# Second cross-attention layer: the first head group's queries placed by 0/1 products, a bank cleared earlier, and the 0/1 mask written by ScalarE

**Profiler page.** One profiled execution on the slowest core, in us unless ns is written; L12 is line 12 of the kernel. 1 busy time (PEld: TensorE's weight loads), 2 busy tenths in 40 slices (PEclk: granted clock), 3 DMA queues, 4 the chain that ended last, 5 costly groups with the idle time before them and its releaser, 6 DMA issues.

```text
span 1293.8 us, 25302 instructions
## 1 busy us (share of the span) xinstructions
PE 1206.0 (93%) x8907; PEld 626.3 (48%) x8907; DVE 1005.5 (78%) x2237; ACT 880.0 (68%) x1154; POOL 630.0 (49%) x348
## 2 busy tenths in 40 slices
PE   7989899999999999979999869999999999998886
PEld 4656444444454446525555531344444444445443
DVE  3437799999999993259999659889888888893676
ACT  3434467667667767548888365689889898897623
POOL 2236513223371040009888137477777777776600
PEclk9999899999999999989999985799999999998998
DMA  6887696676566411104666778145445354400000
GB/s 200 282 261 238 188 202 157 139 187 149 136 147 124 91 15 68 42 0 150 223 218 209 189 210 172 26 75 100 83 85 99 71 98 89 78 1 26 1 1 16
DMA packets 98926, 156.82 MB, mean 121 GB/s; under 512 B 9552, under 2 KB 56400, under 8 KB 98304
## 3 DMA queue, kind: packets, MB, share of 16 engines
q1 hardware_dynamic: 95600, 147.65, 46.2%
q10 hardware_dynamic: 3216, 7.71, 2.0%
HBM read 112.37 MB, written 42.95 MB: 120 GB/s over the span
## 4 chain that ended last, share of the span: by engine, by line
PE 71%; issue 10%; ACT 8%; DVE 6%; DMA 2%; POOL 2%; SPq 1%; ACTq 0%; POOLq 0%; DVEq 0%
PE PS L634 17%; PE PS L584 17%; PE PS L615 16%; PE PS L313 7%; PE PS L322 4%; ACT Pz L756 3%; ACT Pz L754 1%; PE PS L463 1%; POOL Pz L408 1%; PE PS L608 1%; PE PS L905 1%; ACT PS L1102 1%; DVE Pz L677 1%; ACT Pz L375 1%; DMA k_parts<-Pz 1%
## 5 line engine op out<-in xcount | busy, mean ns | idle before, releaser
L756 ACT ACTIVATE Pz<-PS 128x1024 f32<-128x1024 f32 x488 | 475.2, 1020 | 149.7 <-PE PS L615 146.8
L584 PE MATMUL PS<-Kz,Qz 96*128 96x512 bf16 x1024 | 365.2, 400 | 18.6 <-DMA Qz<-q_parts 7.9
L677 DVE CUSTOM_DVE_ANT_0 Pz<-PS,Tz 128x512 bf16<-128x512 f32 x512 | 329.0, 689 | 50.1 <-PE PS L584 49.7
L774 POOL TENSOR_TENSOR Pz<-Pz 128x1024 int32<-128x1024 int32 x128 | 302.8, 2366 | 121.6 <-ACT Pz L756 121.2
L615 PE MATMUL PS<-Qz,Kz 99*128 99x256 bf16 x2048 | 313.4, 276 | 15.2 <-ACT PS L760 9.5
L674 DVE TENSOR_REDUCE mx<-PS 128x1 f32<-128x512 f32 x448 | 289.8, 687 | 22.6 <-PE PS L584 22.0
L634 PE MATMUL PS<-Pz,Vz 128*17 128x256 f32 x4096 | 274.0, 386 | 2.7 <-POOL Pz L774 2.5
L615 PEld LDWEIGHTS PS<-Qz,Kz 99*128 99x128 bf16 x2048 | 190.2, 98 | 139.8 <-issue 46.1
L584 PEld LDWEIGHTS PS<-Kz,Qz 96*128 96x128 bf16 x1024 | 99.2, 98 | 174.4 <-DVE mx L677 73.6
L634 PEld LDWEIGHTS PS<-Pz,Vz 128*17 128x17 f32 x4096 | 94.7, 97 | 138.2 <-issue 71.4
L1238 POOL TENSOR_SCALAR Tz<-Pz 128x1024 bf16<-128x1024 int32 x16 | 58.0, 3628 | 150.9 <-DMA Pz<-in_mask_pieces 150.9
(11 more groups left out here) (232 smaller groups left out, 1315.9 us busy)
## 6 DMA issues: line engine op xcount, KB each, us to landing
k_parts<-Pz SPq DMA_DIRECT2D x192, 128.0 KB
Kz<-k_parts SPq DMA_DIRECT2D x64, 384.0 KB, 4.8
Kz<-k_parts SPq DMA_DIRECT2D x64, 256.0 KB, 5.6
Vz<-v_ones SPq DMA_DIRECT2D x56, 272.0 KB, 6.1
v_ones<-Pz SPq DMA_DIRECT2D x16, 544.0 KB, 3.9
Kz<-k_parts SPq DMA_DIRECT2D x64, 128.0 KB, 6.0
Pz<-in_mask_pieces SPq DMA_DIRECT2D x16, 512.0 KB, 7.1
Pz<-in_ctxT SPq DMA_DIRECT2D x16, 512.0 KB, 4.3
```

The costliest lines, as they stand in the source:

```text
L584: e.matmul(PS[:, unit_bank(L, k, u) if bank is None else bank, :], Qz[0:ROWS, o:o + 128], Kz[b][0:ROWS, hh, c * CH:c * CH + CH], start=Tru ...
L677: e.tensor_tensor_reduce(junk[:, u % 3, :], ps, masks[:, tt, c * CH:c * CH + CH], 1.0, LOWEST, ALU.add, ALU.max, to).then_inc(sem("at_seen ...
L756: m = e.activation(probs(i), PS[:, 2 * (i % 2):2 * (i % 2) + 2, :].rearrange("p a n -> p (a n)"), ACT.Exp)
L774: e.tensor_tensor(to, to, shown[:, i // 2:i // 2 + 1, :].broadcast_to([128, HG, T]), ALU.mult)\
```

**Starting point.**

| what | value |
|---|---|
| time, median of 3 | 1294.77 us (1293.56 to 1297.86) |
| profiled execution, own time | 1295.67 us |
| its span | 1293.8 us |
| mean granted TensorE clock | 0.958 |
| TensorE busy | 1206.0 us (93%) |
| VectorE busy | 1005.5 us (78%) |
| ScalarE busy | 880.0 us (68%) |
| GpSimd busy | 630.0 us (49%) |

**Task.**

```python
x = x + L0_xattn(_layernorm(x), ctx)       # 16 heads of 16, relative-position bias
x = x + L0_ssm(_layernorm(x))              # conv, selective scan, gate
x = x + L0_ffn(_layernorm(x))              # token mix, squared relu, gate
# second layer, cross-attention
Q = query @ Wq.T + bq ; K = key @ Wk.T + bk ; V = value @ Wv.T + bv
energy = einsum('bhqd,bhkd->bhqk', Q, K) / sqrt(16)
energy = where(mask == 0, -1e20, energy)
x = x + einsum('bhqk,bhkd->bhqd', softmax(energy), V) @ Wo.T + bo
x = x + L1_time_mix(_layernorm(x))
x = x + L1_ffn(_layernorm(x))              # linear layers with weights quantised by 1/mean|w|
```

**Modification.**

- The four heads of the first group no longer come from DRAM. GpSimd builds twelve 128x96 tables of 0 and 1 (`qsel`), and for each head three bf16 products, accumulated in PSUM, put the three parts of the queries into the six row blocks; ScalarE copies the 96x512 result to `Qz`. Heads 0 and 1 are placed ahead of the units, head 2 after unit 3 and head 3 after unit 7.
- VectorE scales and splits the first half of the features alone; the second half is scaled ahead of the units and split after the first step's maxima. Each half is stored for itself, and groups 1 to 3 are loaded later.
- The output-bias products on TensorE stand ahead of the layer norm's transposes, and the additions to x ahead of the queries on VectorE; the value bank is cleared before the second half is scaled.
- The scales of the quantised weights (`wq_pe`, `wq_dve`) are made after unit 12.
- ScalarE, in place of GpSimd, writes the 0/1 mask, after the rows of ones.

```diff
@@ -208,7 +208,7 @@
 
         qf = [tile3(K1, 0, 2, R), tile3(Pz, 2048, 2, R)]
         qr = [tile3(K1, 1024, 2, R), tile3(Pz, 3072, 2, R)]
-        qpart = [[tile3(z, o + 512 * a, 2, R // 2).bitcast(BF16) for a in range(3)] for z, o in ((K1, 2048), (Qf, 0))]
+        qpart = [[tile3(z, o + 512 * a, 2, R // 2).bitcast(BF16) for a in range(3)] for z, o in ((K1, 2048), (Qf, 2560))]
 
 
         bo_row = Pz[:, 8640:8896]
@@ -216,6 +216,7 @@
         masks = Tz[:, 0:2 * S].rearrange("p (t s) -> p t s", t=2)
         maskTs = Tz[:, 2 * S:4 * S].rearrange("p (i t) -> p i t", i=NT)
         pairs = maskTs.rearrange("p (i two) t -> p i two t", two=2)
+        qsel = Tz[:, 22528:22528 + 3 * HG * ROWS].rearrange("p (n r) -> p n r", r=ROWS)
         keepcol = cols[:, 52:54]
         keepcolq = cols[:, 54:56]
         keeprow = Pz[:, 6144:6144 + T]
@@ -488,33 +489,83 @@
                                  start=(c == 0), stop=(c == KC - 1))
                 m.then_inc(sem("q_ps"), 1)
 
-        def q_dve(e, L):
+        def q_dve_first(e):
             for half in range(2):
-                e.wait_ge(sem("q_ps"), 2 * L + half + 1)
-                if L == 0:
-                    mark(e.tensor_copy(qf[L][:, half, :], PS[:, 2 + half, :]))
-                else:
-                    mark(e.scalar_tensor_tensor(out=qf[L][:, half, :].rearrange("p (b t) -> p b t", b=B),
-                                                in0=PS[:, 2 + half, :].rearrange("p (b t) -> p b t", b=B),
-                                                scalar=col(CBQ + half), in1=keepq.unsqueeze(1).broadcast_to([128, B, T]),
-                                                op0=ALU.add, op1=ALU.mult))
+                e.wait_ge(sem("q_ps"), half + 1)
+                mark(e.tensor_copy(qf[0][:, half, :], PS[:, 2 + half, :]))
             settle(e)
-            e.tensor_copy(qpart[L][0], qf[L]).then_inc(sem("q_part"), 1)
-            e.wait_ge(sem("q_part"), 3 * L + 1)
-            link(e, e.tensor_tensor(qr[L], qf[L], qpart[L][0], ALU.subtract))
-            e.tensor_copy(qpart[L][1], qr[L]).then_inc(sem("q_part"), 1)
-            e.wait_ge(sem("q_part"), 3 * L + 2)
-            e.tensor_tensor(qpart[L][2], qr[L], qpart[L][1], ALU.subtract).then_inc(sem("q_part"), 1)
-
-        def q_store(e, L):
+            e.tensor_copy(qpart[0][0], qf[0]).then_inc(sem("q_part"), 1)
+            e.wait_ge(sem("q_part"), 1)
+            link(e, e.tensor_tensor(qr[0], qf[0], qpart[0][0], ALU.subtract))
+            e.tensor_copy(qpart[0][1], qr[0]).then_inc(sem("q_part"), 1)
+            e.wait_ge(sem("q_part"), 2)
+            e.tensor_tensor(qpart[0][2], qr[0], qpart[0][1], ALU.subtract).then_inc(sem("q_part"), 1)
+
+        def q_dve_scaled(e, half):
+
+            e.wait_ge(sem("q_ps"), 2 + half + 1)
+            mark(e.scalar_tensor_tensor(out=qf[1][:, half, :].rearrange("p (b t) -> p b t", b=B),
+                                        in0=PS[:, 2 + half, :].rearrange("p (b t) -> p b t", b=B),
+                                        scalar=col(CBQ + half), in1=keepq.unsqueeze(1).broadcast_to([128, B, T]),
+                                        op0=ALU.add, op1=ALU.mult))
+
+        def q_dve_parts(e, half):
+
+            f, r = qf[1][:, half, :], qr[1][:, half, :]
+            p = [qpart[1][a][:, half, :] for a in range(3)]
+            n = 3 + 3 * half
+            settle(e)
+            e.tensor_copy(p[0], f).then_inc(sem("q_part"), 1)
+            e.wait_ge(sem("q_part"), n + 1)
+            link(e, e.tensor_tensor(r, f, p[0], ALU.subtract))
+            e.tensor_copy(p[1], r).then_inc(sem("q_part"), 1)
+            e.wait_ge(sem("q_part"), n + 2)
+            e.tensor_tensor(p[2], r, p[1], ALU.subtract).then_inc(sem("q_part"), 1)
+
+        QBANK = (0, 1, 2, 0)
+
+        def q_pool_tables(e):
+
+            e.memset(qsel, 0.0).then_inc(sem("c_pool"), 1)
+            e.wait_ge(sem("c_pool"), 4)
+            own = identb[:, 0:HG * DH].rearrange("p (h d) -> p h d", d=DH).unsqueeze(2)
+            for part, (r0, n) in enumerate(((0, 3), (3, 2), (5, 1))):
+                to = qsel.rearrange("p (h a) (r d) -> p h a r d", a=3, d=DH)[:, :, part, r0:r0 + n, :]
+                e.tensor_copy(to, own.broadcast_to([128, HG, n, DH])).then_inc(sem("c_pool"), 1)
+
+        def q_pe_place(e, hh):
+
+            if hh == 0:
+                e.wait_ge(sem("c_pool"), 7)
+            if hh == 3:
+                e.wait_ge(sem("q_loaded0"), 6 * 16 + 24)
             for part in range(3):
-                e.wait_ge(sem("q_part"), 3 * L + part + 1)
-                e.dma_start(q_dram[L][part].rearrange("(h p) r -> p h r", h=2), qpart[L][part])\
+                e.wait_ge(sem("q_part"), 3 + part + 1)
+                m = e.matmul(PS[0:ROWS, QBANK[hh], :], qsel[:, 3 * hh + part, :], qpart[1][part][:, 0, :],
+                             start=(part == 0), stop=(part == 2))
+            m.then_inc(sem("q_ps"), 1)
+
+        def q_act_place(e):
+            for hh in range(HG):
+                e.wait_ge(sem("q_ps"), 4 + hh + 1)
+                e.activation(Qz[0:ROWS, hh * R:hh * R + R], PS[0:ROWS, QBANK[hh], :], ACT.Identity)\
+                    .then_inc(sem("q_loaded0"), 24)
+
+        def q_store_first(e):
+            for part in range(3):
+                e.wait_ge(sem("q_part"), part + 1)
+                e.dma_start(q_dram[0][part].rearrange("(h p) r -> p h r", h=2), qpart[0][part])\
                     .then_inc(sem("q_stored"), 16)
 
+        def q_store_half(e, half):
+            for part in range(3):
+                e.wait_ge(sem("q_part"), 3 + 3 * half + part + 1)
+                e.dma_start(q_dram[1][part].rearrange("(h p) r -> h p r", h=2)[half], qpart[1][part][:, half, :])\
+                    .then_inc(sem("q_stored"), 16)
+
         def q_load(e, L, g):
 
-            e.wait_ge(sem("q_stored"), 3 * 16 * (L + 1))
+            e.wait_ge(sem("q_stored"), 3 * 16 * (2 + g // 2 if L else 1))
             for rows, part in enumerate([0, 0, 0, 1, 1, 2]):
                 to = Qz[DH * rows:DH * rows + DH, HG * R * g:HG * R * g + HG * R].rearrange("p (h r) -> p h r", h=HG)
                 of = q_dram[L][part, HG * DH * g:HG * DH * g + HG * DH, :].rearrange("(h d) r -> d h r", d=DH)
@@ -571,7 +622,10 @@
             q, hh, tt, c = unit(u)
             if u % (UNITS // 4) == 0:
                 e.wait_ge(sem(f"at_k{b}{q}"), 48 * (NG * L + g + 1))
-            if b == 0 and u == 0:
+            if L == 1 and k == 0:
+                if u < UNITS // 4 and u % 4 == 0:
+                    e.wait_ge(sem("q_loaded0"), 6 * 16 + 24 * (u // 4 + 1))
+            elif b == 0 and u == 0:
                 e.wait_ge(sem(f"q_loaded{g}"), 6 * 16 * (L + 1))
 
             n = UNITS * k + u
@@ -767,6 +821,7 @@
 
         def at_pool(e):
 
+            e.wait_ge(sem("mask_done"), SHOWN)
             for k in range(STEPS):
                 for i in range(0, NT, 2):
                     e.wait_ge(sem("at_exp"), at_count(1, k, NT, i + 3))
@@ -810,10 +865,17 @@
                 bias_load_cols(e, (0, g))
                 at_load(e, 0, (0, g), 1, masks_of(1))
 
+        WQ_AT = 12
+
         def at_pe(e, L):
             if L == 1:
                 for u in range(UNITS):
                     at_pe_unit(e, L, 0, u)
+                    if u in (3, 7):
+                        q_pe_place(e, 2 + u // 4)
+                    if u == WQ_AT:
+                        for j in range(3):
+                            wq_pe(e, j)
             for u in range(DONE[L]):
                 at_pe_unit(e, L, 1, u)
             at_pe_rows(e, L, 0)
@@ -831,7 +893,12 @@
             if L == 1:
                 for u in range(UNITS):
                     at_dve_unit(e, L, 0, u)
+                    if u == WQ_AT:
+                        for j in range(3):
+                            wq_dve(e, j)
             at_dve_top(e, L, 0)
+            if L == 1:
+                q_dve_parts(e, 1)
             for u in range(DONE[L] + 2):
                 at_dve_unit(e, L, 1, u)
             if L == 0:
@@ -869,6 +936,7 @@
                 for hh in range(HG):
                     for b in range(B):
                         at_act_ones(e, b, hh)
+                shown_act(e)
                 table_of(e, ACT.Exp)
             at_act_rows(e, L, 0)
             for k in range(STEPS):
@@ -1258,13 +1326,12 @@
                 .then_inc(sem("mask_done"), 1)
             e.wait_ge(sem("mask_done"), KEPT)
 
-        def shown_pool(e):
+        def shown_act(e):
 
             e.wait_ge(sem("wq_done"), 3)
             for h in range(4):
-                e.tensor_scalar(shown[:, 4 * h:4 * h + 4, :], pairs[:, 4 * h:4 * h + 4, 0, :], 0.0, 1.0,
-                                ALU.is_equal, ALU.mult).then_inc(sem("mask_done"), 1)
-            e.wait_ge(sem("mask_done"), SHOWN)
+                e.activation(shown[:, 4 * h:4 * h + 4, :], pairs[:, 4 * h:4 * h + 4, 0, :], ACT.Identity,
```

(34 more changed lines are left out.)

**After the run.** New time over old: 0.9966, so close to no change.

The changed kernel took 1290.85 us (median of 20) against 1294.39 us (median of 20) for the kernel before: a ratio of 0.9966, 95% interval 0.9956 to 0.9976, that is 4.4 us less (3.1 to 5.7); the two medians differ by 3.5 us. The profiled execution has an own time of 1290.95 us, a span of 1289.0 us and a mean granted clock of 0.962; the span before was 4.8 us longer.

The account below looks back on a forecast made before the run. Bound by the queries' chain (VectorE's split, DRAM store and load, first unit), then 64 VectorE-bound units. Terms: 7.5 - 0.9 - 0.7 - 1.3 = 4.6 us gained, so 1290.2 us, range 1287.6 to 1292.9.

Parts of the forecast that it names:

- The first unit earlier: Ahead of the 64 units: without the DRAM round trip the first unit starts near 764.9 us, 7.5 us earlier.
- the gate that was named: Ahead of the first unit: ScalarE, busy with weight sums until 764.12 us, ends its first copy near 764.8 us.
- The scale operations inside the units: Six small scale operations, before in the load's shadow, now inside VectorE-bound units: about 0.9 us given back with handoffs.
- Stalls of the units by the placements of heads 2 and 3: In the units: three 512-column products per head delay TensorE at clock 0.50; VectorE's lead hides most, 0.7 us lost.
- The late split of the second half: Behind the units: the second half's split, about 2.2 us, delays the unit TensorE needs before the scores, about 1.3 us.
- The mask on ScalarE: Before the first maxima: ScalarE's later ones and mask cost nothing, and the mask's move off GpSimd gains nothing.

**Why the prediction was right in size, and where its terms were off.**

The measured gain is 4.4 us (3.1 to 5.7; 3.5 us between the medians), the predicted one was 4.6 us. The main cause is the way of the first head group's queries: they no longer go from VectorE to DRAM and back. In the kernel before, the split ended at 765.57 us and the first unit began at 772.40 us, and the chain of waits names the pieces:

```profile
765.59 2.13 DMA q_parts<-Qz
768.11 0.43 SPq L521
...
769.98 2.17 DMA Qz<-q_parts
772.40 0.60 PE PS L584
```

A last store of 256 KB landed after 2.13 us, the issues of six loads came one after the other, and the last load, of 64 KB, landed after 2.17 us. The Trainium skill, "DMA: Bandwidth & Descriptors", section "Anatomy of one DMA", gives a DMA issued by GpSimd a fixed cost of about 2.0 us and adds a term for the bytes. These were issued by SyncE; the load agrees with that sum (an estimate of 2.15 us), the store with the fixed cost but not with the term for its bytes (an estimate of 2.6 us by the page's fit). After the change the first unit follows the end of the (half-size) split by 1.4 us (762.89 to 764.31 us), through a product and a copy.

Counted from VectorE's copy of the transposed x, a point that both kernels share, VectorE's first unit came 9.0 us sooner. Of that 5.4 us are the round trip (6.8 us from the end of the split to TensorE's first unit before, 1.4 us after), 3.3 us the split, which now takes in only the first half of the features and ended 5.9 us behind that copy instead of 9.3 us, and 0.2 us the first unit's product.

With the first group taken from DRAM again in the changed kernel, the ratio to the kernel before was 0.9984, 3.4 us above a kernel that ran beside it and equals the changed one, and the way from that copy to the end of the first step (the output copy of the first of the eight attention steps) grew by 5.3 us, back to within 0.6 us of before. So the 3.3 us of the shorter split alone gain almost nothing there: the reordering that goes with it gives them back inside and behind the units. The other direction is less clear. With the placing alone, in the old order, the ratio was 0.9974 (0.9957 to 0.9990), 3.4 us below before, but its one profiled execution, 3.6 us slower than its own median, shows no gain up to the end of the first step (117.00 us against 116.95 us). The reordering on top of the placing is worth 1.6 us between the timed medians, inside the intervals, and 5 to 6 us between those single executions. That the round trip is the main cause is shown by putting it back; how the rest divides between placing and reordering stays open.

Point by point, from the traces of before and after:

- **The first unit earlier: predicted 7.5 us, measured 8.7 us.** This term was too small. TensorE's first unit went from 16.08 to 7.34 us behind the start of VectorE's copy of the transposed x. The prediction let ScalarE gate it, busy with the weight sums until 764.12 us. That was the step that missed: those sums waited for their DMAs in the kernel before; in the profiled execution after they ran without a gap and ended at 763.13 us, and ScalarE then waited 0.33 us for the placing, so that the split and the placing set the start. In a second execution of the changed kernel the sums did wait, and the first unit came 0.6 us later. So the gate that was named is real, but only in some executions.
- **The scale operations inside the units: predicted 0.9 us, measured 0.87 us.** They stood in the shadow of the load before and stand in a stretch bound by VectorE now. The units took 40.10 us instead of 39.23 us, in six executions with this order within 0.03 us.
- **Stalls of the units by the placements of heads 2 and 3: predicted 0.7 us, measured none.** This step failed. It took the clock of the same units before, 0.50 (1.2 GHz), where TensorE had been idle for 8 us ahead of them. Now the units begin 1.4 us after the split, the clock was at 1.00 (2.4 GHz) until about 773.5 us, the three products took 0.81 us each time and VectorE's lead hid them. With the placing alone in the old order the clock had fallen ahead of the first unit, the three products for head 2 took 1.49 us, VectorE did idle, 0.73 us, and the units took 40.43 us, 1.2 us more than before.
- **The late split of the second half: predicted 1.3 us, measured 1.35 us.** The first scores followed the last unit by 4.34 us instead of 2.99 us. With the split put ahead of the units that distance was 2.99 us again, and the first unit 1.2 us later: it costs about the same on either side.
- **The clock behind the first scores: not in the sum, 0.9 us lost.** TensorE ran at half clock for 12.0 us of the first step instead of 7.2 us, and the step took 58.77 us instead of 57.87 us. With an extra product of 128x512, whose result nothing reads, behind each unit from the fifth on, which left the units at 40.10 us, it was 6.6 us and 57.56 us. Over all eight profiled executions of this study the step grows with the halved stretch from 57.56 us at 6.6 us to 59.23 us at 13.1 us, 0.26 us for each microsecond (1.67 / 6.5). The Trainium skill, "TensorE: Matmul & The Clock Gate", section "Terms", puts the penalty at about (1 - K/N) of the throttled time, where K of N clock pulses pass, so one half at half clock; here only about half of that shows, and the measurement decides. Why the clock came back later stays open. It is not the late split alone: with the split ahead of the units the halved stretch was 11.9 us, and with the placing alone 13.1 us. Nor is it the placing alone: with the queries from DRAM it was 12.1 us. The short stretch of 7.2 us is that of the single profiled execution before, so that a part of the 0.9 us may be its luck and no cost of the change.
- **The mask on ScalarE: predicted nothing, measured nothing.** With GpSimd writing it again (14.45 us instead of 3.89 us) the time was 1290.96 us and every distance up to the first scores the same within 0.01 us. ScalarE's mask ended at 801.87 us, 3.1 us ahead of the reduction behind the last unit.

So the sum came out near the measured time partly by luck, because its misses cancel: 1.5 us too little at the front (counted to VectorE's first unit, 8.97 us) and 0.7 us of stalls that never came, against 0.9 us of clock in the first step, 0.4 us behind it and 0.65 us by which the stages ahead ended later in that execution (8.97 - 0.87 - 1.35 - 0.90 - 0.40 - 0.65 = 4.8 us of span). The last lies inside the spread between executions: the same point lay between 753.9 and 761.1 us in the eight profiled ones.

**What to carry to other kernels.**

Data that only has to move between partitions can go through TensorE with a 0/1 matrix and a copy (1.4 us here) where a store and a load through DRAM took 6.8 us. It was worth it here because the first unit, and behind it a VectorE-bound stretch, waited for that trip. What was in the shadow of such a wait comes onto the path when the wait is gone: price every operation that is moved, and also the small ones, by the engine that binds its new place. Do not carry the granted clock of a stage over to a changed one: read what TensorE did ahead of it, and whether it will still do that.

**What the runs showed of the hardware.**

- TensorE's clock stayed at 1.00 through the units, of 0.61 us each, with one filler product of 128x512 behind each unit's own; with the unit's product alone it fell to 0.50 at about 773.5 us, 9 us after the units began, and stayed there until they ended. In the first step it came back for good between 10.0 and 13.1 us after the first scores, depending on the kernel and the execution.
- ScalarE wrote the 0/1 mask from bf16 to int32 in 3.89 us (four of 128x1024), GpSimd in 14.45 us, with VectorE's 0.61 us a unit untouched by either.
